# Twelve transformer sub-layers on one core: the layer norm regrouped and drawn into the cross attentions' block

## The chip, the cores and the metric

One NeuronCore of a Trainium2 chip runs the whole program. The metric is the device time of one execution in microseconds (us). The engines are PE (TensorE; PEld is its weight loading), DVE (VectorE), ACT (ScalarE), POOL (GpSimd) and SP (SyncE, which here only issues DMAs).

## The reference

Four layers, each of self attention, cross attention and a feed-forward part, on x of 32 batches x 100 positions x 128 features. Every part has the form below; the cross attentions of layers 0, 1 and 3 attend to 1444 context rows per batch (16, 16 and 8 heads; layer 1 with a mask).

```python
x = x + part(_layernorm(x), ...)            # 12 times; _layernorm: (x - mean) / sqrt(var + 1e-5)
# cross attention, layer 1 (0 and 3 are the same without a mask)
q, k, v = split_heads(queries @ Wq + bq), split_heads(keys @ Wk + bk), split_heads(values @ Wv + bv)
scores = where(mask, -1e15, einsum('bhqd,bhkd->bhqk', q, k) / sqrt(HD))
ctx = einsum('bhqk,bhkd->bhqd', softmax(scores), v)
return ctx.reshape(b, sq, d) @ Wo + bo
# layer 2's self attention: the same on x itself, 16 heads of 8 features, with an ALiBi bias
```

## The kernel before, in words

x lies transposed, features on the 128 partitions, 3200 token columns in eight groups of 400. The parts run as stages s0 to s11, one after another. A stage is a block in which each engine has its own program; engines meet through semaphores, each engine works strictly in its written order, and a barrier ends the block.

**Layer norm** (`layer_norm`, L83) is a block of its own, 17 times. Per group, PE multiplies by a matrix of 1/128 (the mean on all partitions, L117), DVE subtracts (L159), ACT squares (L145), and PE adds the variance of each half group as a band of 8 rows into one 128x200 tile (L126). After the last group comes one square root (L147), one reciprocal (L162), then per group PE spreads the rows back to all partitions (L135) and DVE multiplies (L165). With a gain, ACT then scales each group.

**Cross attention** (`cross_attention`, L477; s1x, s4x, s10x) begins after a norm block s1ln, s4ln, s10ln1 which also loads its weights and first contexts. The start then is:

- Queries, per group: PE projects (L738); the value is split in three bfloat16 parts by ACT (L909), DVE (L1075), ACT (L915), DVE (L1082).
- DVE first clears padding (`cleared`, ten memsets) and, after the queries, half of a key tile `kst[0]` (`filled`, L1100).
- Keys of batch 0, units K0: PE projects (L763), ACT reads (L883) and takes the head part (L868), POOL the rest (L974), ACT the middle part (L872), POOL the low part (L977). V and the keys K1 of batch 1 follow in the order `START`, then the maxima.
- SP writes the query parts to DRAM (`put_queries`, two halves of 1600 columns, L663), reads the queries of batch 0 back in stacked rows (`stack_queries`, L668), writes the key parts (`put_parts`, L647), and reads them stacked (`stack_keys`, L656).
- PE multiplies stacked queries with stacked keys (L756) and DVE takes maxima (L1034 or L1037): the row maximum of each score, 48 units a batch (24 in s10x). Their rounding goes through a PE turn, ACT's `shiftT` (L897) and SP's `place_shift` (L674) into the query rows; only then come the scores (L809), exponentials (L920) and values (L827) of the batch.

A `Ring` plans three PSUM banks for all small units; a bank is used again when its reader is through. Batches then follow at 35 to 40 us each.

**Layer 2's self attention** (`narrow_self_attention`, L1424, s6a) works in 128 steps of four heads. PE makes the scores of a step (L1505, 32 partitions of the array), DVE adds the bias and takes the maximum (L1605, L1608), ACT takes exponentials (L1557), DVE the reciprocal, POOL multiplies (L1547), PE turns the tile (L1512), DVE and ACT copy it by turns (L1613, L1562), and each fourth step PE multiplies with the values (L1522) and makes one projection (`fill`). PE issues scores in pairs at odd steps, each after its bank is free (`t_ready`).

Of the kernel before, what the change touches and what calls it, by code (L numbers as in the profile page):

```python
# [22 lines left out]
TOK = B * S  # L23
GB = 4
# [58 lines left out]
def layer_norm(nc, name, G, src, dst, gain=None, shift=None, loads=(), given=None):  # L83

    HALF, BANDS = GT // 2, 2 * NG  # L90
    ROWS = 128 // BANDS
    with Stage(nc, name) as st:
        mean = [st.ps(f"mean{j}", [128, BANK]) for j in range(2)]
        var = st.ps("var", [128, BANK])
        back = [st.ps(f"back{j}", [128, BANK]) for j in range(2)]
        square = [st.sb(f"square{j}", [128, GT]) for j in range(2)]
        inverse = st.sb("inverse", [128, HALF])
        first = st.sb("first", [128, 1])
        mean_ready, centred, squared, var_ready, std_ready, inverted, spread, normed, scaled = (
            st.sem(n) for n in ("mean_ready", "centred", "squared", "var_ready", "std_ready", "inverted", "spread",  # L100
                                "normed", "scaled"))
        block = st.ctx.enter_context(nc.Block())

        def columns(g):
            return slice(g * GT, (g + 1) * GT)

        @block.sync
        def _(sp):
            for landed, pairs in loads:
                for into, s in pairs:  # L110
                    sp.dma_start(into, s).then_inc(landed, 16)

        @block.tensor
        def _(pe):
            def mean_of(g):
                after(pe, centred, g - 1)
                nc.tensor.matmul(mean[g % 2][:, 0:GT], G["mean_mat"][:, :], src[:, columns(g)],  # L117
                                 start=True, stop=True).then_inc(mean_ready, 1)

            mean_of(0)  # L120
            mean_of(1)
            for g in range(NG):
                pe.wait_ge(squared, g + 1)
                for u in (2 * g, 2 * g + 1):
                    at = (BANDS - 1 - u) * ROWS
                    m = nc.tensor.matmul(var[:, 0:HALF], G["mean_band"][:, at:at + 128], square[g % 2][:, u % 2 * HALF:(u % 2 + 1) * HALF],  # L126
                                         start=(u == 0), stop=(u == BANDS - 1))
                m.then_inc(var_ready, 1)
                if g + 2 < NG:
                    mean_of(g + 2)  # L130
            pe.wait_ge(inverted, 1)
            for g in range(NG):
                after(pe, normed, g - 1)
                for u in (2 * g, 2 * g + 1):
                    m = nc.tensor.matmul(back[g % 2][:, u % 2 * HALF:(u % 2 + 1) * HALF], G["pick"][:, u, :], inverse[:, :],  # L135
                                         start=True, stop=True)
                m.then_inc(spread, 1)

        @block.scalar
        def _(act):  # L140
            nc.scalar.activation(first[:, :], G["eps"][:, :], ACT.Sqrt)
            for g in range(NG):
                act.wait_ge(centred, g + 1)
                after(act, var_ready, g - 1)
                nc.scalar.activation(square[g % 2][:, :], dst[:, columns(g)], ACT.Square).then_inc(squared, 1)  # L145
            act.wait_ge(var_ready, NG)
            nc.scalar.activation(inverse[:, :], var[:, 0:HALF], ACT.Sqrt, bias=G["eps"][:, :]).then_inc(std_ready, 1)  # L147
            if given is not None:
                act.wait_ge(*given)
            if gain is not None:  # L150
                for g in range(NG):
                    act.wait_ge(normed, g + 1)
                    nc.scalar.activation(dst[:, columns(g)], dst[:, columns(g)], ACT.Identity, bias=shift, scale=gain).then_inc(scaled, 1)

        @block.vector
        def _(dve):
            for g in range(NG):
                dve.wait_ge(mean_ready, g + 1)
                nc.vector.tensor_tensor(dst[:, columns(g)], src[:, columns(g)], mean[g % 2][:, 0:GT],  # L159
                                        ALU.subtract).then_inc(centred, 1)  # L160
            dve.wait_ge(std_ready, 1)
            nc.vector.reciprocal(inverse[:, :], inverse[:, :]).then_inc(inverted, 1)  # L162
            for g in range(NG):
                dve.wait_ge(spread, g + 1)
                nc.vector.tensor_tensor(dst[:, columns(g)], dst[:, columns(g)], back[g % 2][:, 0:GT],  # L165
                                        ALU.mult).then_inc(normed, 1)
# [310 lines left out]
def cross_attention(nc, name, G, I, norm, acc, src, H, wq, bq, wk, bk, wv, bv, wo, bo, masked):  # L477
# [70 lines left out]
    with Stage(nc, name) as st:  # L548
# [18 lines left out]
        norm(early)  # L567
# [29 lines left out]
        zps = st.ps("zps", [128, BANK])  # L597

# [26 lines left out]
        def _(sp):  # L625
# [78 lines left out]
            def body(b, j):  # L704
# [9 lines left out]
                if b <= B - 3:  # L714
                    put_parts(b + 2, j)
                    sp.wait_ge(qst_in[j], loaded(b, j, X))
                    sp.wait_ge(shift_step, 6 * (b + 1))
                    stack_queries(b + 2, j)
# [16 lines left out]
        def _(pe):  # L735
# [95 lines left out]
            pe.wait_ge(weights_in, 16 * len(loads))  # L831
# [3 lines left out]
            for unit, _ in START:  # L835
# [27 lines left out]
        def _(act):  # L863
# [63 lines left out]
            act.wait_ge(weights_in, 16 * len(loads))  # L927
# [6 lines left out]
            for unit, reader in START:  # L934
                if reader == "act":
                    ring_unit(-1, 1, unit)
                    if unit == ("K0", 2):
                        head(0, 0)
                    if unit == ("V", 2):
                        mid(0, 0)  # L940
# [30 lines left out]
        def _(pool):  # L971
# [20 lines left out]

            if masked:
                mask(0, 0)
            rest(0, 0)
# [23 lines left out]
        def _(dve):  # L1019
# [64 lines left out]
            link = Link(dve, cleared, CLEARS, 0)  # L1084
            link(nc.vector.memset(spart_all[:, :], 0.0))
            for n in range(3):
                link(nc.vector.memset(kpart[n][:, S2:NCH * KC], 0.0))
            for j in range(2):
                link(nc.vector.memset(v1_all[j][:, :], 1.0))
                link(nc.vector.memset(v1[j][:, NCH - 1, :, :], 0.0))  # L1090
                link(nc.vector.memset(v1[j][0:LAST, NCH - 1, :, d:d + 1], 1.0))
            link.end()
# [6 lines left out]
            link = Link(dve, filled, FILLS, 0)  # L1099
# [1763 lines left out]
```

## Time and profile before

| what | value |
|---|---|
| median of 3 runs (lowest to highest) | 6624.7 us (6621.35 to 6634.77) |
| the profiled execution, its span | 6630.79 us, 6629.1 us |
| PE, DVE, ACT, POOL busy | 6003.4, 4283.8, 3830.2, 1496.8 us |
| mean granted TensorE clock | 0.954 of full |
| DMA | 709 MB, 107 GB/s over the span |

Busy shares are means over unlike stages. What a change in one stage is worth is read from that stage: which wait ends last there. Times in rows are us from the span's start.

### The profile page before, as it was taken

Reading aid. Unit: us, or ns where it says so; the run is one execution under the profiler, and the core shown is the slowest. Engines: PE = TensorE matmul, PEld = TensorE weight load, DVE = VectorE, ACT = ScalarE, POOL = GpSimd, SP = SyncE. Lnnn points to the kernel's source line nnn. Section 1 sums busy time; section 2 is a strip of 40 time slices with the busy share of each in tenths; the row PEclk is TensorE's granted clock in tenths of the full one; section 3 lists DMA queues with packets and bytes.
Section 4 is the critical chain, followed back from the end, with each engine's and each line's share of the span. In section 5 each row is a group of like instructions: output and inputs, shape, how many; then the busy total and the mean of one; then the engine's idle time right before and its main releaser. Section 6 shows DMA issues by size and latency. Waiting matters only on the chain. (4 is left out here: it accounts for less than half of the span.)

```text
span 6629.1 us, 184907 instructions
## 1 busy us (share of the span) xinstructions
PE 6003.4 (91%) x74689; PEld 3825.1 (58%) x74689; DVE 4283.8 (65%) x10040; ACT 3830.2 (58%) x9376; POOL 1496.8 (23%) x1058
## 2 busy tenths in 40 slices
PE   7987999999999988999999999988878997899988
PEld 5654555555655654666666655555646555566664
DVE  6756888888455657777777634575345774666652
ACT  4763767776424654666666644485424774566652
POOL 1221111111101224334443200041011221222211
PEclk9997999999899997999999999878989999899998
DMA  0005556656110006555565311002522001878740
GB/s 27 1 1 164 163 163 174 169 157 169 45 60 14 2 27 184 158 156 158 162 170 159 97 50 37 17 2 79 186 76 75 2 2 51 247 242 243 236 144 14
DMA packets 293180, 709.13 MB, mean 107 GB/s; under 512 B 115354, under 2 KB 146728, under 8 KB 291712
## 3 DMA queue, kind: packets, MB, share of 16 engines
q1 hardware_dynamic: 289280, 689.13, 35.4%
q8 instruction: 581, 9.52, 0.6%
q0 software_dynamic: 3072, 8.46, 0.5%
q14 instruction: 247, 2.02, 0.1%
HBM read 438.82 MB, written 243.08 MB: 103 GB/s over the span
## 5 line engine op out<-in xcount | busy, mean ns | idle before, releaser
L1034 DVE CUSTOM_DVE_ANT_0 s4x_junk<-s4x_ps_ring,s4x_maskb 100x482 f32<-100x482 f32 (+1 forms) x1536 | 929.5, 656 | 274.8 <-PE s4x_ps_ring L756 241.4
L1037 DVE TENSOR_REDUCE s1x_seg_max<-s1x_ps_ring 100x1 f32<-100x482 f32 (+1 forms) x1536 | 909.4, 652 | 174.6 <-PE s1x_ps_ring L756 172.8
L920 ACT ACTIVATE s4x_p<-s4x_ps_sc 128x800 f32<-128x800 f32 x768 | 601.4, 836 | 122.5 <-PE s4x_ps_sc L809 121.4
L920 ACT ACTIVATE s1x_p<-s1x_ps_sc 128x800 f32<-128x800 f32 x768 | 599.0, 836 | 65.4 <-PE s1x_ps_sc L809 64.9
L1037 DVE TENSOR_REDUCE s10x_seg_max<-s10x_ps_ring 100x1 f32<-100x482 f32 (+1 forms) x768 | 460.7, 652 | 246.9 <-PE s10x_ps_ring L756 231.4
L756 PE MATMUL s1x_ps_ring<-s1x_kst,s1x_qmax 48*100 48x482 bf16 (+1 forms) x1536 | 413.4, 401 | 47.3 <-DVE s1x_seg_max L1037 20.7
L756 PE MATMUL s4x_ps_ring<-s4x_kst,s4x_qmax 48*100 48x482 bf16 (+1 forms) x1536 | 342.9, 395 | 21.5 <-DMA s4x_kst<-k_parts 18.0
L827 PE MATMUL s1x_ps_zps<-s1x_p,s1x_v 128*32 128x100 f32 x12288 | 346.4, 254 | 0.0
L827 PE MATMUL s4x_ps_zps<-s4x_p,s4x_v 128*32 128x100 f32 x12288 | 344.1, 252 | 0.3 <-issue 0.3
L920 ACT ACTIVATE s10x_p<-s10x_ps_sc 128x800 f32<-128x800 f32 x384 | 299.3, 835 | 50.7 <-PE s10x_ps_sc L809 50.3
L974 POOL TENSOR_TENSOR s1x_krest<-s1x_k 128x1444 f32<-128x1444 f32 x32 | 93.8, 2932 | 932.9 <-ACT s1x_k L868 932.9
L827 PEld LDWEIGHTS s1x_ps_zps<-s1x_p,s1x_v 128*32 128x32 f32 x12288 | 260.8, 110 | 73.2 <-issue 38.4
L827 PEld LDWEIGHTS s4x_ps_zps<-s4x_p,s4x_v 128*32 128x32 f32 x12288 | 258.8, 110 | 72.9 <-issue 64.9
L430 DVE TENSOR_TENSOR s5f_hid<-s5f_acted,s5f_wt 128x400 f32<-128x400 f32 x256 | 147.5, 576 | 230.2 <-ACT s5f_acted L342 227.1
L809 PEld LDWEIGHTS s4x_ps_sc<-s4x_qst,s4x_kst 51*128 51x128 bf16 x6144 | 231.5, 94 | 110.3 <-issue 1.3
L756 PE MATMUL s10x_ps_ring<-s10x_kst,s10x_qmax 96*100 96x482 bf16 (+1 forms) x768 | 231.8, 389 | 62.2 <-DMA s10x_kst<-k_parts 58.6
L809 PE MATMUL s4x_ps_sc<-s4x_qst,s4x_kst 51*128 51x100 bf16 x6144 | 277.6, 204 | 0.0
L801 PE MATMUL s4x_ps_sc<-s4x_maskbT,ident_bf 64*128 64x400 bf16 x1536 | 270.9, 334 | 0.0
L801 PE MATMUL s4x_ps_sc<-s4x_maskbS,s4x_swap 64*128 64x400 bf16 x1536 | 266.6, 329 | 0.0
L342 ACT ACTIVATE s5f_acted<-s5f_ps_gate,s5f_b 128x400 f32<-128x400 f32 x256 | 151.9, 594 | 196.6 <-PE s5f_ps_gate L272 196.6
L272 PE MATMUL s5f_ps_gate<-xn,s5f_w 128*128 128x400 f32 x576 | 243.6, 505 | 0.7 <-ACT s5f_hid L337 0.7
L297 PE MATMUL s5f_ps_out<-s5f_hid,s5f_w 128*128 128x400 f32 x576 | 242.5, 503 | 0.0
(667 smaller groups left out, 13676.3 us busy)
## 6 DMA issues: line engine op xcount, KB each, us to landing
k_parts<-s1x_k SPq DMA_DIRECT2D x192, 384.0 KB, 6.5
s1x_kst<-k_parts SPq DMA_DIRECT2D x256, 288.0 KB, 4.7
k_parts<-s4x_k SPq DMA_DIRECT2D x192, 384.0 KB, 6.7
s4x_kst<-k_parts SPq DMA_DIRECT2D x256, 288.0 KB, 4.7
k_parts<-s10x_k SPq DMA_DIRECT2D x192, 384.0 KB, 5.3
s10x_kst<-k_parts SPq DMA_DIRECT2D x128, 576.0 KB, 6.1
s7xa_ctx<-in_ctx SPq DMA_DIRECT2D x32, 768.0 KB, 4.2
s1x_ctx<-in_ctxT SPq DMA_DIRECT2D x32, 722.0 KB, 7.2
```

What stands on the lines that cost most here:

```text
L272: m = nc.tensor.matmul(gate_ps[j][:, 0:GT], w1_sb[:, e, parts[c]], x, start=True, stop=True)
L297: nc.tensor.matmul(out_ps[a % 2][:, 0:GT], w2_sb[:, e, c, :], hid[v % 3][:, :], start=start, stop=stop).then_inc(hid_used, 1)
L342: nc.scalar.activation(acted[j][:, :], gate_ps[j][:, 0:GT], ACT.Gelu_apprx_tanh, bias=b1_sb[:, u:u + 1]).then_inc(act_done, 1)
L430: nc.vector.tensor_tensor(hid[v % 3][:, :], src[:, :], wt[a % 2][:, e, :], ALU.mult).then_inc(hid_ready, 1)
L756: m = nc.tensor.matmul(bank[0:S, 0:w], qmax[bj][rows(x, RQ), pair, :], kst[bj][rows(x, RQ), pair, at:at + w], start=True, stop=True)
L801: nc.tensor.matmul(dst, pick[at, :], tile, start=(y == 0), stop=False, skip_group_check=True)
L809: m = nc.tensor.matmul(sc[g % 2][:, y, slot * S:(slot + 1) * S], kst[j][rows(x, RS), pair, c * KC:(c + 1) * KC], qst[j][rows(x, RS), pair, ...
L827: m = nc.tensor.matmul(zps[32 * n:32 * n + 32, quad * S:(quad + 1) * S], v1_all[j][:, at:at + 32], tile, start=(c == 0), stop=(c == NCH - 1))
L920: nc.scalar.activation(p[g % NP][:, :, :], sc[g % 2][:, :, 0:4 * S], ACT.Exp, scale=scale).then_inc(exp_done, 1)
L974: nc.gpsimd.tensor_tensor(krest[:, :], k[:, :], kpart[0][:, 0:S2], ALU.subtract).then_inc(k_used, 1)
L1034: nc.vector.tensor_tensor_reduce(junk[((3 * pair + sg) * X + x) % 2][:, 0:w], bank[0:S, 0:w], maskb[bj][:, at:at + w], 1.0, -3.0e38, ALU.a ...
L1037: nc.vector.tensor_reduce(top, bank[0:S, 0:w], AX.X, ALU.max).then_inc(ring_dve, 1)
```

## The change

1. `norm_programs` replaces the body of the norm. It returns one program per engine. The variance has bands of 16 rows per whole group, in two tiles (groups 0 to 4, groups 5 to 7). The square root of the first tile comes after the fifth square, and the reciprocals, now on 128x400 each, are cut in quarters of 100 columns that DVE does between its subtractions and multiplications. The spread goes through the two mean banks. All 17 norms use it, 14 as blocks of their own.
2. In the three cross attentions the norm's programs run at the head of the attention's own block. PE projects K0 after the fifth variance, ACT reads it and takes the head part after the norm's last root; both clearing jobs go from DVE to POOL, before its first key rest. SP issues the keys' writes first, then only the first 400 query columns, the stacked keys, the stacked queries, and then the other 2800 columns.
3. In s6a PE issues four scores at every fourth step, after all four banks are free.
4. `pick` in the init stage has 8 instead of 16 copies.

```diff
@@ norm_programs
+    ROWS, SPLIT, QUARTER = 16, 5, GT // 4
+    def tensor(pe, middle=None):
+        mean_of(0)
+        mean_of(1)
+        for g in range(NG):
+            pe.wait_ge(squared, g + 1)
+            at = 128 - (g + 1) * ROWS
+            nc.tensor.matmul(var[part(g)][:, 0:GT], G["mean_band"][:, at:at + 128], square[g % 2][:, :], ...)
+            if g + 2 < NG:
+                mean_of(g + 2)
+            if g == 5 and middle:
+                middle()
+        pe.wait_ge(centred, NG)
+        for g in range(NG):
+            pe.wait_ge(inverted, 4 * (part(g) + 1))
+            if g >= 2:
+                pe.wait_ge(normed, g - 1)
+            nc.tensor.matmul(mean[g % 2][:, 0:GT], G["pick"][:, g, :], inverse[part(g)][:, :], ...)
+    def scalar(act, middle=None):
+        for g in range(NG):
...
+            if g == SPLIT:
+                root(0)
+        root(1)
+        if middle:
+            middle()
...
+    def vector(dve):
+        for g in range(SPLIT + 1):
+            centre(g)
+        invert(0, 0)
+        centre(6)
+        invert(0, 1)
+        centre(7)
+        invert(0, 2)
+        invert(0, 3)
+        for g in range(4):
+            multiply(g)
+            invert(1, g)
+        for g in range(4, NG):
+            multiply(g)
...
             def put_queries(half):
-                cols = slice(half * TOK // 2, (half + 1) * TOK // 2)
-                sp.wait_ge(q_low, (half + 1) * NG // 2)
+                cols = slice(GT, TOK) if half else slice(0, GT)
+                sp.wait_ge(q_low, NG if half else 1)
...
-            put_queries(0)
-            put_queries(1)
-            for half in range(2):
-                sp.wait_ge(q_out[half], 96)
-            stack_queries(0, 0)
+            for landed, pairs in early:
+                for into, s in pairs:
+                    sp.dma_start(into, s).then_inc(landed, 16)
             sp.wait_ge(cleared, CLEARS)
             sp.wait_ge(filled, FILLS)
             put_parts(0, 0)
+            put_queries(0)
             for part in range(NPART):
                 stack_keys(0, 0, part)
+            sp.wait_ge(q_out[0], 96)
+            stack_queries(0, 0)
+            put_queries(1)
             sp.wait_ge(qmax_in[0], loaded(0, 0, X))
             copy_queries(0, 0)
             stack_queries(1, 1)
...
@@ cross_attention, PE (ACT's first_keys also ends with head(0, 0), and mid(0, 0) follows its norm)
+            def first_keys():
+                pe.wait_ge(weights_in, 16 * len(loads))
+                for unit, _ in START[0:3]:
+                    ring_unit(-1, 1, unit)
+            norm_tensor(pe, first_keys)
...
@@ cross_attention, POOL (the same lines leave DVE, and so do the ten of `cleared`)
+            link = Link(pool, filled, FILLS, 0)
+            link(nc.gpsimd.memset(kst[0][:, :, 0:S2].bitcast(F32), TWO_ONES))
+            link(nc.gpsimd.memset(kst[0][:, :, S2:NCH * KC], 0.0))
...
+            rest(0, 0)
             if masked:
                 mask(0, 0)
-            rest(0, 0)
...
@@ narrow_self_attention, scores(u)
-                after(pe, t_ready, u - 3)
+                if g == 0:
+                    after(pe, t_ready, u)
...
-            for s in range(-5, STEPS + 3):
-                if s % 2 and s + 5 < STEPS:
-                    scores(s + 5)
-                    scores(s + 6)
+            for s in range(-4, STEPS + 3):
+                if s % 4 == 0 and s + 4 < STEPS:
+                    for g in range(4):
+                        scores(s + 4 + g)
```

## Rows read from the trace of the kernel before

**Rows 1.** The page, part 1: busy time of each engine, its share, instructions.
```profile
PE 6003.4 (91%) x74689; PEld 3825.1 (58%) x74689; DVE 4283.8 (65%) x10040; ACT 3830.2 (58%) x9376; POOL 1496.8 (23%) x1058
```

**Rows 2.** Windows, the three starts: us, busy per engine (instructions), granted clock, DMA share, GB/s.
```profile
503.20:568.20 65.00, 37.50 (x135) 23.63 (x135) 28.29 (x46) 22.57 (x40) 14.87 (x6) 0.82 0.49 170
2446.20:2510.40 64.20, 36.55 (x135) 22.93 (x135) 28.82 (x46) 24.90 (x41) 18.78 (x7) 0.83 0.53 180
5581.70:5646.10 64.40, 38.23 (x134) 24.76 (x135) 28.63 (x46) 30.80 (x49) 14.39 (x5) 0.81 0.49 174
```

**Rows 3.** Timeline, norm s4ln: start, duration, engine, line, operation, count, [idle before].
```profile
2446.27 1.58 PE L117 MATMUL s4ln_ps_mean<-xT,mean_mat 128*128 128x400 f32 x4 [1.50 <-PEq L48]
...
2454.86 0.54 ACT L145 ACTIVATE s4ln_square<-xn 128x400 f32<-128x400 f32 x1 [0.81 <-DVE xn L159]
...
2459.28 0.43 ACT L147 ACTIVATE s4ln_inverse<-s4ln_ps_var,eps 128x200 f32<-128x200 f32 x1 [1.03 <-PE s4ln_ps_var L126]
2459.74 1.40 DVE L162 RECIPROCAL s4ln_inverse<-s4ln_inverse 128x200 f32<-128x200 f32 x1 [2.06 <-ACT s4ln_inverse L147]
...
2461.20 7.86 PE L135 MATMUL s4ln_ps_back<-s4ln_inverse,pick 128*128 128x200 f32 x32 [1.96 <-DVE s4ln_inverse L162]
...
2469.09 0.57 DVE L165 TENSOR_TENSOR xn<-xn,s4ln_ps_back 128x400 f32<-128x400 f32 x1 [0.35 <-PE s4ln_ps_back L135]
```

**Rows 4.** Timeline of PE, the spread of norm s6ln.
```profile
4257.77 6.45 PE L135 MATMUL s6ln_ps_back<-s6ln_inverse,pick 128*128 128x200 f32 x32 [1.95 <-DVE s6ln_inverse L162]
```

**Rows 5.** Timeline of the start of s4x, up to its first maximum.
```profile
2475.90 1.18 DVE L1075 SCALAR_TENSOR_TENSOR s4x_qrest<-s4x_ps_sc,s4x_bias,s4x_q 128x400 f32<-128x400 f32 x2
...
2488.48 2.93 POOL L974 TENSOR_TENSOR s4x_krest<-s4x_k 128x1444 f32<-128x1444 f32 x1 [14.11 <-ACT s4x_k L868]
...
2496.32 4.59 SPq L647 DMA_DIRECT2D k_parts<-s4x_k  x6
...
2503.82 3.58 SPq L656 DMA_DIRECT2D s4x_kst<-k_parts  x8
...
2510.35 0.66 DVE L1034 CUSTOM_DVE_ANT_0 s4x_junk<-s4x_ps_ring,s4x_maskb 100x482 f32<-100x482 f32 x1 [17.90 <-issue]
```

**Rows 6.** Stacked queries s4x_qmax, issues from 2490 to 2512: issue to landing.
```profile
DMA to landing us min/median/max: 2.2/10.9/11.7
```

**Rows 7.** Windows of s4x: query writes; stacked key reads.
```profile
2504.00:2518.00 14.00, 7.94 (x15) 2.09 (x15) 7.65 (x27) 2.69 (x2) 10.88 (x4) 0.50 0.97 176
...
2482.00:2495.00 13.00, 7.59 (x35) 4.30 (x33) 8.76 (x9) 9.75 (x17) 5.00 (x2) 0.99 0.97 378
```

**Rows 8.** Timeline, POOL and ACT, before the first scores of s4x.
```profile
2538.35 3.85 POOL L984 TENSOR_SCALAR s4x_maskb<-s4x_mask 100x1444 bf16<-100x1444 uint8 x1 [18.91 <-DMA s4x_mask<-in_mask]
...
2545.23 1.41 ACT L872 ACTIVATE s4x_k<-s4x_krest 128x1444 bf16<-128x1444 f32 x1 [14.68 <-POOL s4x_krest L974]
```

**Rows 9.** Timeline of SP, the shift of batch 0 in s10x.
```profile
5665.62 0.81 SPq L674 DMA_DIRECT2D s10x_qst<-s10x_shiftT  x1
```

**Rows 10.** Windows of s6a: its loop, and one stretch of it.
```profile
4272.00:4542.00 270.00, 241.84 (x1933) 139.32 (x1932) 202.52 (x477) 226.33 (x1119) 109.06 (x128) 0.73 0.01 1
...
4304.00:4312.00 8.00, 8.00 (x58) 4.54 (x54) 5.94 (x17) 7.38 (x38) 3.47 (x5) 0.50 0.01 2
```

**Rows 11.** Timeline of PE in s6a: scores, four, one, and pairs.
```profile
4272.06 1.47 PE L1505 MATMUL s6a_ps_b<-s6a_kT,s6a_qT 32*100 32x400 f32 x8
4274.26 0.91 PE L1505 MATMUL s6a_ps_b<-s6a_kT,s6a_qT 32*100 32x400 f32 x2 [0.73 <-DVE s6a_t L1605]
...
4307.60 1.66 PE L1505 MATMUL s6a_ps_b<-s6a_kT,s6a_qT 32*100 32x400 f32 x4
...
4316.66 1.66 PE L1505 MATMUL s6a_ps_b<-s6a_kT,s6a_qT 32*100 32x400 f32 x4
...
4409.47 0.92 PE L1505 MATMUL s6a_ps_b<-s6a_kT,s6a_qT 32*100 32x400 f32 x4
```

**Rows 12.** Timeline of the init stage.
```profile
8.09 4.15 DVE L2725 COPY pick<-ident 128x128 f32<-128x128 f32 x16
```

More of the change, by code:

```diff
@@ L83, in layer_norm @@
 def layer_norm(nc, name, G, src, dst, gain=None, shift=None, loads=(), given=None):
-    HALF, BANDS = GT // 2, 2 * NG
-    ROWS = 128 // BANDS
     with Stage(nc, name) as st:
[L93 to L101, printed above, removed]
+        mean, var = ([st.ps(f"{n}{j}", [128, BANK]) for j in range(2)] for n in ("mean", "var"))
@@ L102, in layer_norm @@
+        tensor, scalar, vector, _ = norm_programs(nc, G, st, src, dst, mean, var, gain, shift, given)
         block = st.ctx.enter_context(nc.Block())
-        def columns(g):
-            return slice(g * GT, (g + 1) * GT)
         @block.sync
@@ L114, in _ @@
         def _(pe):
[L115 to L137, printed above, removed]
+            tensor(pe)
         @block.scalar
         def _(act):
-            nc.scalar.activation(first[:, :], G["eps"][:, :], ACT.Sqrt)
@@ L142, in _ @@
[L142 to L153, printed above, removed]
+            scalar(act)
@@ L155, in _ @@
         @block.vector
         def _(dve):
[L157 to L166, printed above, removed]
+            vector(dve)
@@ L597, in cross_attention @@
         zps = st.ps("zps", [128, BANK])
+        norm_tensor, norm_scalar, norm_vector, norm_done = norm_programs(
+            nc, G, st, norm[0], src, [sc[0][:, j, :] for j in range(2)], [sc[1][:, j, :] for j in range(2)], *norm[1:])
         cleared, filled, pads_set = (st.sem(n) for n in ("cleared", "filled", "pads_set"))
@@ L834, in _ @@
             pe.wait_ge(cleared, CLEARS)
-            for unit, _ in START:
+            for unit, _ in START[3:]:
                 ring_unit(-1, 1, unit)
@@ L925, in copy_sums, with first_keys @@
                 nc.scalar.activation(zraw[:, 0:n], zps[:, 0:n], ACT.Copy).then_inc(zraw_done, 1)
-            act.wait_ge(weights_in, 16 * len(loads))
+            def first_keys():
+                act.wait_ge(weights_in, 16 * len(loads))
+                for unit, _ in START[0:3]:
+                    ring_unit(-1, 1, unit)
+                head(0, 0)
+            norm_scalar(act, first_keys)
+            mid(0, 0)
             query_head(0)
@@ L933, in _ @@
             act.wait_ge(cleared, CLEARS)
-            for unit, reader in START:
+            for unit, reader in START[3:]:
                 if reader == "act":
                     ring_unit(-1, 1, unit)
[L937 to L940, printed above, removed]
                     if unit == ("K1", 2):
@@ L1082, in query_low @@
                 nc.vector.tensor_tensor(qpart[2][:, g * GT:(g + 1) * GT], qrest[g % 2][:, :], qpart[1][:, g * GT:(g + 1) * GT], ALU.subtract).then_inc(q_low, 1)
[L1084 to L1092, printed above, removed]
+            norm_vector(dve)
             dve.wait_ge(weights_in, 16 * len(loads))
@@ L2715, in _ @@
             def _(dve):
-                rows = 128 // (2 * NG)
-                link = Link(dve, made, 5 + 2 * NG, 0)
+                rows = 16
+                link = Link(dve, made, 5 + NG, 0)
                 link(nc.vector.memset(G["mean_mat"][:, :], 1.0 / D))
@@ L2723, in _ @@
                 link(nc.vector.tensor_copy(G["ident_bf"][:, :], G["ident"][:, :]))
-                for g in range(2 * NG):
+                for g in range(NG):
                     link(nc.vector.tensor_copy(G["pick"][:, g, :], G["ident"][:, g * rows:g * rows + 1].to_broadcast([128, 128])))
```

72 lines of the change are left out of this document (62 added, 10 removed).

## The prediction, made before the result was known

> **What bounds the kernel now.** I read the page first: PE is busy for 91% of the span [rows 1], but that is a mean over stages, and the change touches no stage in its steady state except s6a. So I looked for stretches in which PE isn't busy, by windows. Three stand out: from the first instruction of the norm to the first maximum of s1x, s4x and s10x, 65.0, 64.2 and 64.4 us in which PE works 37.5, 36.6 and 38.2 us [rows 2]. Then the timeline of one of them, engine by engine, and SP's issues and the DMA rate beside it, because the last wait there is a DMA's. The reader is to see a serial chain: norm to t = 23.4 us (t counts from the norm's first matmul) [rows 3], queries, first key rest at 42.2, key writes at 50.1, stacked key reads at 57.6, first maximum at 64.1 [rows 5]. While the queries are written, from 2482 to 2495, the DMA engines are full at 378 GB/s, and while keys are read stacked, from 2504 to 2518, full at 176 GB/s [rows 7]. s6a is another matter: 270 us with PE busy for 241.8, ACT for 226.3, and a mean granted clock of 0.73 [rows 10], that is, about 54% of it at 1.2 GHz, the rest at 2.4. Where the clock is at 1.2 GHz, PE is busy without a gap (8.00 of 8 us at 0.50) and ACT is not (7.38) [rows 10].
>
> **Part 1, the norm by itself (14 blocks).** DVE's reciprocals grow from one of 1.40 us [rows 3] to eight on 100 columns. Half of 1.40 is 0.70 each, 5.6 us in all. What hides them is the idle time of DVE, which waits for PE and ACT in most of the norm. By step, t from the first matmul: the fifth square ends at 9.1 (2454.86 + 0.54 - 2446.27) [rows 3]; the first root, 400 columns instead of 200, by the length of a square about 0.6, ends at 9.8; DVE's first quarter runs from 9.8 to 10.5, so that the next subtraction comes about 1.0 us later than before. Then square, variance, quarter, subtraction, square and variance lead to the second root at 13.9 to 14.5, where the single root began at 13.0 [rows 3]. But now the first five groups are inverted by 13.7, and their spread need not wait for the second root: it starts at about 13.8, before at 14.9. Multiplications and quarters alternate at some 1.2 us a group until 19.8; then spread and multiply of groups 5 to 7, at 0.85 each, end at about 22.5. Before it was 23.4 (2469.09 + 0.57 - 2446.27) [rows 3]. The gap of 1.96 us before the spread goes, and that gap has a price now: PE then drops to 1.2 GHz, and the spread takes 7.86 us, against 6.45 in s6ln, where it stayed at 2.4 [rows 3, 4]. If the clock dips later in the new norm, when PE waits for multiplications, up to 1.4 us come back. So each norm lies between -0.9 and +0.5 us; I take -0.3, 14 x -0.3 = -4 us, with ends of -13 and +7.
>
> **Part 2, the starts.** Removed from the chain: the barrier between norm and attention and DVE's padding memsets, which together keep the first query rest until t = 29.6, 6.2 us after the norm's last multiplication [rows 3, 5], and above all the order in which the first keys wait for all queries. Added to the norm's chain: three K0 projections in the middle of PE's program, about 2.4 us at full clock; the sixth and seventh variances queue behind them. That takes the end of the norm from 22.5 to some 23.2, no later than before. They also put ctx[0] on PE's path. SP issues it behind ten small loads at some 0.45 us each (8 issues in 3.58 [rows 5]), so at 4.5; 722 KB at 378 GB/s [rows 7] and 2.2 us to land [rows 6] make it 8.7, and PE wants it at 10.6. A later landing would move the norm's end by as much.
>
> The keys: variances end at 14.6, root 15.2, ACT reads K0 until 17 (three times 0.6), head until 18.4 (1.41, as the middle part of rows 8), POOL's rest 2.93 [rows 5] until 21.4, ACT's middle until 22.8, POOL's low until 25.7. POOL has inherited memsets, but it begins them at t = 0 and is wanted at 18.4: the ten took DVE less than 6.2 us [rows 3, 5], and with the key tile I take 11. Key writes go out at 26, before at 50.1: 24 us earlier. From there to the stacked reads 7.5 us (2503.82 - 2496.32) [rows 5], to 33.8 with the 400 query columns behind them.
>
> Now the queue that the stacked queries are moved past. The 176 GB/s stretch is the 8 reads of rows 5, and the stacked queries of batch 1, issued behind them, land after 10.9 to 11.7 us, those issued on an empty queue after 2.2 [rows 6]. So this queue works in order. Before, batch 0's stacked queries went out before the keys, and the first maximum began when the first quarter of the keys had landed, 6.5 us after the issue [rows 5]. Now the queries of batch 0 are issued behind all eight key reads and land some 13 us plus 1 to 2 after these begin: 35 + 13 + 2 = 50, first maximum at 51 instead of 64. The key chain's 24 us and the query chain shrink to 13 us. I take 12.5 in s1x.
>
> Next, SP's `put_queries(1)`: 2800 columns, seven eighths of what took 13 us [rows 7], 11 us of full DMA engines, now sit before the stacked queries and the key writes of batch 1: 50 + 11 + 3 (query copies) + 6 (2.36 MB of key writes at 378 GB/s) = 70 to 71, 20 us after the first maximum. In s1x this hides behind the 48 maxima of batch 0, up to 0.66 each [rows 5], some 30 us. In s4x the mask of batch 1 is loaded behind these keys' stacked reads, and its POOL instruction starts 28.0 us after the first maximum [rows 5, 8]; POOL's rest of batch 2 is behind it, ACT's middle part waits 14.68 us for that [rows 8], and ACT's copy of the shift stands behind the middle part. Now the reads of batch 1 (6 of 8, 10 us) end at 81, the mask starts at 83.5, 32.3 us after the first maximum, and the shift is 4 us later: 13 - 4 = 9 us remain. In s10x there are only 24 maxima, and the shift at 5665.62 [rows 9] hangs by the same chain (head 1.41, rest 2.93, middle 1.41) on the key writes of batch 1, which thus landed at 83.9 - 6.4 = 77.5 and now at 71: 6 us remain. Its norm also has a gain, so that ACT scales eight groups before the middle part, which makes the key writes 3 us later, under the same cover. Sum: -12.5 - 9 - 6 = -27.5 us. The ends are worked out from the same rows: -57 (3 x 19, if the stacked queries landed with the first keys) and -10 (if the queue took about 6 us more from each).
>
> **Part 3, s6a.** Scores use 32 partitions of the array. A pair takes 0.92 us at 2.4 GHz and 1.66 at 1.2, one alone 0.91, four issued at once 1.47 [rows 11]. So four cost what two cost. A round of four steps at 1.2 GHz lasts 9.06 us (4307.60 to 4316.66 [rows 11]); without the second pair 7.4, still above ACT's 226.3 / 32 = 7.1 [rows 10]. At 2.4 GHz ACT and DVE bound, and nothing is won there: 124 us at 7.1 are 17.5 rounds. The other 14.5 rounds share 146 us, 10.1 each, and can win up to 1.66 each: -24 us. The new wait stands on PE for `t_ready` of the step just begun on DVE; queued behind it are the turn of the step before and a projection, and DVE waits for the scores about 1.0 us later, just what four take at 2.4 GHz: 0 to 0.2 us a round, 3 us at most. Against it: PE has less to do, and the clock may lie longer at 1.2 GHz; if it did so throughout, 32 rounds of 10.1 - 1.66 = 8.4 come to 270, nothing won. I take -10 between -24 and +3.
>
> The Trainium skill has a figure for such packing: "TensorE: Matmul & The Clock Gate", Part 3, gives 3.07 for four row tiles against one after another. The four at once of rows 11 show more. By the page's figure a quad would cost a third more than a pair, and this part would be about -7.
>
> **Part 4.** Init: 8 of 16 copies at 4.15 / 16 = 0.26 us [rows 12], -2.1 us, nothing beside it.
>
> **Sum.** -4 - 27.5 - 10 - 2.1 = -43.6 us. The profiled execution took 6630.8 us, 1.7 more than its span and 6.1 more than the median of the runs; 6630.8 - 43.6 = 6587.2, on the scale of the median 6581.
>
> **Rivals.**
>
> - The stacked queries don't wait for all keys (the queue lets small reads through). For it: the spread over 16 engines; against it: 10.9 us in rows 6. Then 3 x 19 instead of 27.5: 6581 - 29.5 = 6551.
> - Only the starts gain. The clock lies at 1.2 GHz in all of s6a (0 instead of -10), and the norms dip at their end (+7 instead of -4): 6581 + 21 = 6602. For it: the spread of s4ln, after PE's pause, runs at the low clock [rows 3, 4]. Against it: in s6a the same work, packed tighter, is no pause.
> - The starts' gain doesn't last: the first batches run into the DMA queue, which carries the same bytes, and the chain catches up. Against it: the DMA engines are half idle in these starts (0.49 to 0.53 [rows 2]). -27.5 becomes about 0: 6608.
> - Slower: the quarters are not hidden. DVE has 8 x 0.7 - 1.40 = 4.2 us more in each of 17 norms, +71 us, if nothing overlaps. It decides from (27.5 + 10 + 2.1) / 17 = 2.3 us a norm on; at the full 4.2 the time is 6581 + 4 + 71 = 6656. Against it: DVE waits in each of its gaps in rows 3 for PE or ACT.
>
> **How the numbers follow.** Chances: forecast 0.60, rivals in this order 0.12, 0.18, 0.06, 0.04. About 0.2% (13 us) is what a measurement of this kernel tells from no change, so faster means below 6611. Faster: 0.60 + 0.12 + 0.17 + 0.03 = 0.92; within: 0.05, from the edges of the second and third rival; slower 0.03. The range 6553 to 6607 holds forecast, first and second rival up to their outer halves; the terms' own ends added would reach further, but they hardly fall together.
>
> **What would show it.** Right: in s1x the first maximum at t = 50 to 52, key writes at 26, and SP's stacked queries landing 11 us or more after their issue; in s10x the shift's issue 5 to 7 us earlier than 84 after the norm's start; standalone norms at 22 to 24 us; quads of 0.9 and 1.7 us in s6a and a loop of 250 to 265 us. Wrong: a first maximum before 46 or after 57; a norm above 25 us; a clock in s6a below 0.6 with a loop of 270 or more; a batch of s1x that is longer in its steady state than before.

## The result, and the profile after

The changed kernel took 6557.7 us (median of 4 runs); its ratio to the kernel before is 0.9893, 95% interval 0.9879 to 0.9907, that is 71 us less on a median of 6628 (23 runs of the kernel before, beside the first experiments); by the four runs of the kernel before that stand beside the result itself, median 6623.0, it is 65 us. The forecast was 0.9934, -43.6 us. On its scale (6623.0 to 6624.7 before) the ratio makes 6552 to 6554, at the lower end of its range, 6553. The sign and the chain were right, the size was 1.5 to 1.6 times the forecast. The profiled execution took 6559.4 us, 71.4 less than the one before.

One trace can't tell whether a stage gained 6 or 10 us: s10x took 843.2 and 853.0 us in two traces of the changed kernel itself. So the table sets means against means, each over the traces of all kernels below in which the part is old or new. A stage reaches from the first matmul of its norm to that of the next.

| part | old (traces) | new (traces) | gain | forecast |
|---|---|---|---|---|
| s1 | 1218.9 (4) | 1206.5 (7) | 12.4 | 12.5 |
| s4 | 1357.3 (4) | 1346.9 (7) | 10.4 | 9 |
| s10x | 852.5 (4; 842.6 to 862.0) | 844.3 (7; 839.8 to 853.0) | 8.2 | 6 |
| s6, with its norm | 303.5 (4) | 279.7 (9) | 23.8 | 10 |
| all other stages, with 13 norms | 2886.7 (2) | 2872.5 (14; 2866.5 to 2877.9) | 14.2 | 4 |
| init, to the first norm | 13.2 | 11.2 | 2.0 | 2.1 |

The gains add up to 71.0, and the two profiled executions differ by 71.4. The three starts, on which the forecast spent most of its working, came within 4 us together (the ranges of s10x overlap, so its own 8.2 is known only to some 5 us); 14 of the missing 27 us lie in s6a and 10 in the other stages with their norms.

Page of the changed kernel, part 1, and windows of the three starts (columns as in [rows 2]), each from the norm's first matmul to the first maximum:

```profile
PE 5931.6 (90%) x74145; PEld 3693.7 (56%) x74145; DVE 4318.1 (66%) x10115; ACT 3839.7 (59%) x9393; POOL 1526.9 (23%) x1094
```
```profile
497.90:549.40 51.50, 37.31 (x103) 18.14 (x103) 22.47 (x41) 23.32 (x41) 27.44 (x18) 0.83 0.57 171
2420.20:2472.60 52.40, 32.91 (x103) 16.19 (x103) 25.68 (x41) 25.88 (x42) 33.69 (x20) 0.91 0.65 176
5518.30:5569.60 51.30, 35.91 (x102) 17.68 (x103) 23.86 (x41) 30.74 (x50) 27.05 (x18) 0.87 0.55 173
```

PE lost 72 us of busy time, as much as the program, though the starts removed none of its work: most of it is s6a. The starts last 51.5, 52.4 and 51.3 us where [rows 2] has 65.0, 64.2 and 64.4.

SP in the start of s4x (the norm's first matmul is at 2420.24), the landing of the stacked queries by the list of DMA issues (KB each, us from issue to landing), and the first maximum:

```profile
2446.13 4.28 SPq L686 DMA_DIRECT2D k_parts<-s4x_k  x6
2450.45 3.92 SPq L702 DMA_DIRECT2D q_parts<-s4x_q  x6
2454.41 4.86 SPq L695 DMA_DIRECT2D s4x_kst<-k_parts  x8
2459.32 0.94 SPq L707 DMA_DIRECT2D s4x_qmax<-q_parts  x2
2460.30 4.82 SPq L702 DMA_DIRECT2D q_parts<-s4x_q  x6
```
```profile
s4x_qmax<-q_parts SPq DMA_DIRECT2D x2, 75.0 KB, 12.1
```
```profile
2472.57 0.66 DVE L1099 CUSTOM_DVE_ANT_0 s4x_junk<-s4x_ps_ring,s4x_maskb 100x482 f32<-100x482 f32 x1 [14.69 <-PE s4x_ps_ring L799]
```

Keys are written at t = 25.9 (forecast 26, before 50.1 [rows 5]), read stacked at 34.2 (35), and the stacked queries, issued behind them at 39.1, land 12.1 us later, where 2.2 were enough on an empty queue [rows 6]. That is the forecast's new last wait: the page of the changed kernel puts 11.4 of the 14.5 us for which PE waits before these products in s4x down to that landing.

```profile
L799 PE MATMUL s4x_ps_ring<-s4x_kst,s4x_qmax 48*100 48x482 bf16 (+1 forms) x1536 | 342.1, 394 | 14.5 <-DMA s4x_qmax<-q_parts 11.4
```

A standalone norm, s7ln: PE's first and last group, and DVE's last multiplication:

```profile
4489.52 1.58 PE L103 MATMUL s7ln_ps_mean<-xT,mean_mat 128*128 128x400 f32 x4 [1.43 <-PEq L48]
...
4508.52 2.60 PE L121 MATMUL s7ln_ps_mean<-s7ln_inverse,pick 128*128 128x400 f32 x6 [0.79 <-DVE s7ln_inverse L153]
...
4511.16 0.57 DVE L157 TENSOR_TENSOR xn<-xn,s7ln_ps_mean 128x400 f32<-128x400 f32 x1 [0.42 <-PE s7ln_ps_mean L121]
```

It ends at 22.2 us (4511.16 + 0.57 - 4489.52). The spread stays at 2.4 GHz: the last three groups take 2.60 us in six records (the profile records each multiplication twice), 0.43 each, where [rows 3] has 32 records of half the columns in 7.86.

s6a: a window of its loop, and its four scores at 2.4 and at 1.2 GHz:

```profile
4237.00:4482.50 245.50, 189.72 (x1930) 117.60 (x1932) 204.34 (x477) 224.91 (x1119) 109.08 (x128) 0.81 0.01 2
```
```profile
4345.44 0.93 PE L1559 MATMUL s6a_ps_b<-s6a_kT,s6a_qT 32*100 32x400 f32 x8 [1.87 <-DVE s6a_t L1659]
...
4464.94 1.67 PE L1559 MATMUL s6a_ps_b<-s6a_kT,s6a_qT 32*100 32x400 f32 x8
```

Four scores cost what a pair cost in [rows 11]. Against [rows 10] PE's busy time falls from 241.8 to 189.7 us, 52 us, more than the 40 or so that 32 pairs of 0.92 to 1.66 us make; the mean clock rose as well, from 0.73 to 0.81.

### The profile page after: what moved, and what is told of

It reads as the page before. It is cut to its first block and busy times, and to the rows that moved or that the text cites. A ratio compares the mean times of both kernels' runs of the same rounds, so it can differ in the third digit from the quotient of the medians.

```text
span 6557.1 us, 183996 instructions
## 1 busy us (share of the span) xinstructions
PE 5931.6 (90%) x74145; PEld 3693.7 (56%) x74145; DVE 4318.1 (66%) x10115; ACT 3839.7 (59%) x9393; POOL 1526.9 (23%) x1094
## 5 line engine op out<-in xcount | busy, mean ns | idle before, releaser
L799 PE MATMUL s4x_ps_ring<-s4x_kst,s4x_qmax 48*100 48x482 bf16 (+1 forms) x1536 | 342.1, 394 | 14.5 <-DMA s4x_qmax<-q_parts 11.4
```

The lines of the kernel that those rows point to most:

```text
L799: m = nc.tensor.matmul(bank[0:S, 0:w], qmax[bj][rows(x, RQ), pair, :], kst[bj][rows(x, RQ), pair, at:at + w], start=True, stop=True)
```

## The experiments

Times are medians, each with its ratio to runs of the kernel before on the same chip and the interval.

### The parts one by one

`norm_alone`: the kernel before with the new `layer_norm`, and nothing else but the smaller `pick`.

> The kernel before with the new norm alone (17 norm blocks of their own, 8 copies of pick in the init stage); the cross attentions and s6a stay as before. The profiles of before and after leave some 19 us to the 14 standalone norms and the blocks behind them, where the forecast had 4. Theory clock: the pause before the spread is gone, the clock stays at 2.4 GHz, and the block behind a norm opens at 2.4 too: 17 x -1.35 = -23, with init -25 us, 6623 becomes 6598. Rival as forecast: only the norm's own steps count, 17 x -0.3 - 2 = -7, 6616, and the rest of the 19 us is scatter between two profiles.

6620.7 us, 0.9987 [0.9978, 0.9996]: -9 us, of which 2 are init. That is about what the steps of the norm give, and under the -23 of the clock theory, whose size is not borne out; its trace has norms of 22.2 us, but others of 23.1 to 24.4 where PE begins the norm at 1.2 GHz.

`gap_filled`: the kernel before with four multiplications that nobody reads.

```diff
+            for _ in range(4):
+                nc.tensor.matmul(back[0][:, 0:GT], G["mean_mat"][:, :], G["pick"][:, 0:4, 0:GT // 4], start=True, stop=True)
             pe.wait_ge(inverted, 1)
```

> The kernel before with its old norm, and four multiplications without a reader put on PE between the last variance and the wait for the reciprocal (4 x 0.42 us at 2.4 GHz, into the bank that the spread writes next). Nothing is taken from the chain of the norm. Theory clock: PE doesn't pause, the spread runs at 2.4 GHz, norms end at 22.0 to 22.5 us instead of 23.4 to 24.2 and the next block opens at 2.4: about -20 us, 6603. Theory order (the early root and the quarters are what gains): nothing, 6623, or up to 2 us more.

6621.8 us, 0.9982 [0.9972, 0.9992], -12 us. Norm s7ln of this kernel, PE's first matmuls, the filled gap and the spread, and DVE's last two multiplications:

```profile
4532.31 1.58 PE L117 MATMUL s7ln_ps_mean<-xT,mean_mat 128*128 128x400 f32 x4 [1.43 <-PEq L48]
...
4545.12 2.85 PE L132 MATMUL s7ln_ps_back<-pick,mean_mat 128*128 128x400 f32 x8
4547.81 6.34 PE L137 MATMUL s7ln_ps_back<-s7ln_inverse,pick 128*128 128x200 f32 x32
...
4553.51 1.25 DVE L167 TENSOR_TENSOR xn<-xn,s7ln_ps_back 128x400 f32<-128x400 f32 x2 [0.36 <-PE s7ln_ps_back L137]
```

The spread starts 0.6 us later than behind an empty gap (t = 15.5; 14.9 in [rows 3]), takes 6.34 us instead of 7.86, and the norm ends at 22.45. Seven norms end so. Work that nobody needs thus buys about as much as the whole regrouping; the two intervals overlap, so the runs don't rank them. Since nothing is taken from the norm's chain here, its gain is that of the clock. How much of the regrouping's own gain is clock and how much is order, no run separates.

`quads_alone`: the kernel before with part 3 of the change.

> The kernel before with the four scores at once in s6a, nothing else. Theory PE's work: a round of four steps loses the 1.3 us that PE spent on its second pair, at both clocks: s6a shorter by 24 us, 6599, alone as within the whole change. As forecast: -10, 6613, if the 24 us of the profile need the shifted clock that the earlier stages leave.

6608.0 us, 0.9967 [0.9956, 0.9978], -22 us; the loop of s6a takes 237.7 us. `pairs_back` is the counterpart: the changed kernel with the old pairs.

> The changed kernel with the old pairs of scores in s6a (waits and issue order of before there); norm, cross starts and init stay changed. It asks what parts 1, 2 and 4 bring together. From single parts: the whole is 0.9893 of before, the four scores alone 0.9967, so the rest would be 0.9926, 6579 on a scale of 6628. The forecast's terms give -4 - 27.5 - 2.1 = -33.6, 0.9949, 6594; the stages of the two profiles add up to about -45, 0.9932, 6583.

6583.4 us, 0.9925 [0.9908, 0.9941], -50 us, and an s6a loop of 265.7 us. The whole and the two halves agree (50 + 22 = 72, each of them known to some 10 us), so the parts add up as far as these runs tell, and s6a doesn't need what the stages before it leave.

### What the four scores save

`quads_twice`: every group of four issued twice.

> The changed kernel with every group of four scores in s6a issued twice in a row (the second four write the same banks again with the same values); waits and issue order stay the changed ones. Theory PE's work: the time of two fours is that of the two pairs before, s6a comes back to 275 to 285 us and the whole to about 6580, with a granted clock near 0.73. Rival waits: what gained is the single wait per four steps and the free stretch behind it; then s6a stays below 263 us and the whole near 6560.

6574.2 us, 0.9926 [0.9912, 0.9939]. Some 14 to 22 of the 24 us come back (14 by the two loops, 17 by the medians, 22 by the ratios). That fits neither theory whole: the clock moved too, and the scores count as ready only after the second issue, so that DVE gets them later. So two kernels put an unread multiplication on PE ahead of each wait for POOL, in the changed kernel:

```diff
             def turn(u):
-                pe.wait_ge(pr_ready, u + 1)
                 after(pe, prT_odd if u % 2 else prT_even, u // 2)
+                nc.tensor.matmul(tps[u % 2][:, 0:200], G["mean_mat"][:, :], src[:, 0:200], start=True, stop=True)
+                pe.wait_ge(pr_ready, u + 1)
```

> The changed kernel; in s6a PE does one multiplication without a reader (200 columns, 0.21 us at 2.4 GHz) before each wait for POOL's product, into the bank that the turn writes next. PE's work per round of four steps goes from 4.3 to 5.1 us at 2.4 GHz, about that of the old pairs (4.9). Theory pauses: the clock falls where PE pauses, so that filled pauses keep it up: mean clock over 0.9 (now 0.81), the loop 230 to 240 us (now 245.5), the whole about 6548. Theory work: PE's own time counts, the loop goes to 258 to 270 us, the whole to 6570 to 6580.

> The same with 400 columns (0.42 us at 2.4 GHz each): 6.0 us of PE's work in a round that ACT limits to 7.0. Theory pauses: clock near 1.0, loop 225 to 240 us, the whole 6540 to 6550. Theory work: at 1.2 GHz a round is then 12 us of PE; with the clock at 0.8 the loop is 290 us or more, the whole 6600.

6564.9 us, 0.9894 [0.9875, 0.9912], and 6571.1, 0.9902 [0.9883, 0.9921]: the clock rose as the theory of the pauses has it, but the gain that it forecast (6548 and 6540 to 6550) didn't come. `pairs_filled` has the old pairs and the 200 columns:

> The kernel with the old pairs in s6a (pairs_back, loop 265.7 us at a mean clock of 0.74) and the unread multiplication of 200 columns before each wait for POOL's product, that lifted the clock of the changed kernel's s6a from 0.81 to 0.95 at an unchanged loop. Theory low clock: pairs cost time only where PE runs at 1.2 GHz; with the clock above 0.9 the loop is 240 to 252 us, the whole 6562 to 6570, although PE has 0.8 us more to do per round. Theory order (one wait per four steps): the loop stays at 262 us or more, the whole 6585 or more.

6560.0 us, 0.9890 [0.9873, 0.9906]. The loops of s6a, from the first score to the last values, in `pairs_back`, `quads_twice`, `s6a_fill200`, `s6a_fill400` and `pairs_filled` (us, busy time of PE, PEld, DVE, ACT, POOL, granted clock, DMA share, GB/s):

```profile
4237.40:4503.10 265.70, 237.37 (x1929) 136.11 (x1932) 202.40 (x477) 226.53 (x1119) 109.30 (x128) 0.74 0.01 2
```
```profile
4239.10:4498.70 259.60, 198.44 (x2189) 119.28 (x2188) 204.45 (x477) 225.03 (x1119) 109.30 (x128) 0.88 0.01 2
```
```profile
4234.80:4480.20 245.40, 210.89 (x2186) 144.87 (x2188) 205.52 (x477) 224.48 (x1119) 109.14 (x128) 0.95 0.01 2
```
```profile
4240.10:4489.30 249.20, 235.81 (x2186) 142.99 (x2188) 205.73 (x477) 225.42 (x1119) 109.39 (x128) 0.99 0.01 2
```
```profile
4239.30:4479.60 240.30, 228.08 (x2189) 146.76 (x2188) 204.13 (x477) 224.75 (x1119) 109.28 (x128) 0.98 0.01 2
```

The reader is to compare the first and the last: the same pairs, PE with more to do, and 25 us less, because the clock went from 0.74 to 0.98. With the clock up, pairs and fours are alike (240.3 and 245.4), ACT is busy for 94% of the loop of `pairs_filled`, and more clock brings nothing (0.81, 0.95, 0.99: 245.5, 245.4, 249.2). Pairs cost time only while PE ran at 1.2 GHz; the fours take out PE's work that was too much there. The order theory has fallen. Open are why the clock of `quads_twice` rose, and how much of its longer loop is the later scores rather than PE's work: no run separates them.

### The starts

`keys_behind`: K0 projected and read behind the norm.

```diff
-            norm_tensor(pe, first_keys)
+            norm_tensor(pe)
+            first_keys()
```
(and the same on ACT)

> The changed kernel with the keys K0 of the three cross attentions projected and read behind the norm instead of during it (still one block, and the order of the queue stays). Theory of the forecast: the key chain sets the first key writes, which go from t = 27.9 to about 35, first maxima from 51.4 to 58 or 59, some +6 in each of three stages, +18 to +20, 6576. Rival: the order of the queue alone made the gain (stacked queries behind keys); then the first maximum stays below 54 and the whole within 5 us of 6557.

6582.2 us, 0.9916 [0.9900, 0.9932]. First maxima at 60.5, 58.3 and 55.9; the three stages of its one trace are 24 us longer than the new means of the table (8.8 + 6.7 + 8.1), its runs by the ratios 15, with an interval of some 14 either way. So of the 31 us of the starts some 15 to 24 hang on the keys during the norm; that the rest is the common block and the order of the queue is not shown by itself.

`rest_first`: `put_queries(1)` ahead of the stacked queries.

> The changed kernel with the other 2800 query columns issued ahead of the stacked queries of batch 0. Theory of a queue in order: the stacked queries land 11 us later, the first maximum of s1x and s4x goes from t = 51.4 and 52.3 to 62 or 63. Rival, small reads pass: it stays at 51 to 53.

One run, 6591.0 us. First maxima at 60.8, 61.4 and 61.7, 9 to 10 us later: in s4x SP issues the stacked queries at 2471.84, at t = 41.5 instead of 39.1, and the maximum waits 23.75 us for its scores.

```profile
2469.00 2.80 SPq L702 DMA_DIRECT2D q_parts<-s4x_q  x6
2471.84 5.90 SPq L707 DMA_DIRECT2D s4x_qmax<-q_parts  x2
...
2491.77 0.66 DVE L1099 CUSTOM_DVE_ANT_0 s4x_junk<-s4x_ps_ring,s4x_maskb 100x482 f32<-100x482 f32 x1 [23.75 <-PE s4x_ps_ring L799]
```

The small reads didn't pass what was ahead of them: the first rival of the prediction is out.

`queries_ahead`: the stacked queries of batch 0 ahead of the stacked keys.

```diff
             put_queries(0)
+            sp.wait_ge(q_out[0], 96)
+            stack_queries(0, 0)
             for part in range(NPART):
                 stack_keys(0, 0, part)
-            sp.wait_ge(q_out[0], 96)
-            stack_queries(0, 0)
```

> The changed kernel with the stacked queries of batch 0 issued ahead of the stacked keys (which thus wait for the 400 query columns to be written). Theory of a queue in order: the queries land about 2 us after their issue at t = 39, the keys begin 3 to 4 us later than now and PE waits for their first quarter only: first maximum at 46 to 47 instead of 51.4. In s1x these 4.5 us last; in s4x and s10x the mask and the key writes of batch 1, which then go out 4 us later, give it back: together -4 to +1. Rival: the 16 engines let small reads pass, so the place in the queue is worth nothing: first maximum later by 3 to 4 us, +10.

6557.5 us, 0.9881 [0.9861, 0.9900], not told apart from the changed kernel. The first maxima move to 44.6, 44.3 and 46.0, 5 to 8 us earlier and a little before the expected 46 to 47, but the shift of batch 0 to 80.1, 88.8 and 74.9 only (84.8, 88.2 and 73.2 in `changed_again`): s1x keeps the gain, s4x and s10x don't, as expected.

`groups_late`: the other query groups one by one, behind the key writes of later batches.

> The changed kernel without the 2800 query columns ahead of batch 1: SP writes one group of 400 columns behind the key writes of each of the batches 2 to 8. Theory of the forecast: those 11 us in the queue cost s4x 4 us (mask of batch 1) and s10x 6 to 7 us (key writes of batch 1), s1x nothing: -8 to -11, 6548. Rival: what remains there is not theirs (the gap from first maximum to the first scores is the work of DVE and PE), and six more short writes a batch stand in SP's way: 0 to +5.

6569.2 us, 0.9901 [0.9883, 0.9919]: the gain didn't come. In s10x the key writes of batch 1 do land 7.5 us earlier (stacked reads of batch 1 issued behind them at t = 59.7 instead of 67.2), but the shift moves by 0.6 us only. In the changed kernel ACT waits there for the keys, with the shift's copy behind them; now it waits for the maxima through PE's turn:

```profile
5585.60 1.41 ACT L917 ACTIVATE s10x_k<-s10x_k 128x1444 bf16<-128x1444 f32 x1 [4.76 <-DMA k_parts<-s10x_k]
```
```profile
5596.17 0.24 ACT L947 ACTIVATE s10x_shiftT<-s10x_ps_ring 24x100 bf16<-24x100 bf16 x1 [4.25 <-PE s10x_ps_ring L816]
```

In s4x the mask of batch 1 does start earlier, 21.9 us after the first maximum instead of 28.5, but the shift is issued at +40.6 instead of +37.0. DVE and POOL there, in the changed kernel and in `groups_late`:

```profile
2505.01 2.91 POOL L1026 TENSOR_TENSOR s4x_krest<-s4x_k 128x1444 f32<-128x1444 f32 x1
...
2505.26 2.70 DVE L1124 CAST s4x_spart<-s4x_shift 100x16 bf16<-100x16 f32 x1
```
```profile
2510.82 3.26 POOL L1043 TENSOR_SCALAR s4x_maskbT<-s4x_mask8T 128x1200 bf16<-128x1200 uint8 x1
2511.01 3.10 DVE L1129 CAST s4x_spart<-s4x_srest 100x16 bf16<-100x16 f32 x1
...
2514.16 3.27 POOL L1044 TENSOR_SCALAR s4x_maskbS<-s4x_mask8S 128x1200 bf16<-128x1200 uint8 x1
2514.36 3.10 DVE L1133 CAST s4x_spart<-s4x_shift 100x16 bf16<-100x16 f32 x1
```

A cast of 1600 numbers lasts until POOL's instruction ends (2511.01 + 3.10 = 2514.11, 2510.82 + 3.26 = 2514.08). Before and after the change it was POOL's key rest that held one cast (1.94 us before, 2.70 after); here the mask, come early, holds two. `mask_behind` makes POOL wait for the shift:

```diff
             def maskT(b, j):
                 ...
+                if b == 1:
+                    pool.wait_ge(shift_step, 6)
```

> The kernel with the query groups spread over the batches (groups_late), and POOL's mask conversion of batch 1 in s4x waits until DVE has made the shift of batch 0. There two casts of DVE, 0.17 us elsewhere, took 3.10 us each, each of them until a mask instruction of POOL ended. Theory (POOL holds up DVE's casts): the casts take 0.17 again, the shift is issued 34 to 36 us after the first maximum instead of 40.6 (36.9 in the changed kernel). Rival (the casts are slow for another reason): they stay at 2 to 3 us, shift at 40.

```profile
2507.94 0.17 DVE L1127 CAST s4x_spart<-s4x_shift 100x16 bf16<-100x16 f32 x1
...
2508.36 0.17 DVE L1131 CAST s4x_spart<-s4x_srest 100x16 bf16<-100x16 f32 x1
...
2509.14 3.24 POOL L1045 TENSOR_SCALAR s4x_maskbT<-s4x_mask8T 128x1200 bf16<-128x1200 uint8 x1 [1.18 <-DVE s4x_spart L1135]
```

One run, 6560.1 us. 0.17 us each, shift issued 34.4 us after the first maximum (2509.65 against 2475.27): shown. The Trainium skill states it on "SBUF — State Buffer", section "SBUF: two separate sides": VectorE and GpSimd share one pair of ports; a GpSimd instruction, or a VectorE instruction that uses both ports or reads two inputs from SBUF, holds the pair until it is through, and the other engine is blocked. The three long casts shown above agree with it: each ends within 0.04 us of POOL's instruction. Which port mode a cast uses, no run here shows.

### A start that is better still

`start_again` has the last three edits together, and `changed_again` is the changed kernel beside it.

> The changed kernel with three things together in the cross starts: stacked queries of batch 0 ahead of the stacked keys (first maximum 44 to 46), the other query groups spread over the batches, and POOL's mask conversion of batch 1 behind the shift of batch 0. Theory of the queue and of the casts: shift in s1x at about 79 (now 85), in s4x at 80 (now 89), in s10x at 70 (now 73.6): -6, -8, -3, 17 us under the changed kernel. Rival: the next waits (keys of batch 1 by POOL and ACT) give it back within the first batches, 0 to -4.

> The changed kernel as it is, beside the two others on the same chip: 6557 on a scale of 6628, ratio 0.989; its cross starts and s6a as in its first profile within 5 us a stage.

6539.9 us, 0.9855 [0.9838, 0.9873], against 6563.1, 0.9888 [0.9870, 0.9906]: 23 us less by the medians, 22 by the ratios; the two intervals overlap a little, so the size is uncertain by some 10 us or more. The shift of batch 0 is issued at 77.7, 82.5 and 65.3 us where `changed_again` has 84.8, 88.2 and 73.2, 21 us in all. (Of `changed_again` itself s10x took 10 us longer than in the first trace, not within the 5 expected.) In s10x neither the earlier queries (74.9) nor the earlier keys (73.0) brought anything alone, because each left the other wait standing; together they bring 8 us. By the medians it beats both kernels.

## Why the prediction was wrong in size

- **What bounds.** Right for the parts that the forecast looked at: the starts are bound by the serial chain, s6a by PE at 1.2 GHz.
- **The starts.** Right by mechanism and size: 31 us against 27.5. First maxima at 51.4, 52.3 and 51.3 (forecast 51), key writes at 27.9, 25.9 and 29.2 (26, and 3 later in s10x), `rest_first` and the 12.1 us show the queue. In s4x one link was named wrongly: the mask of batch 1 starts at +28.5, not +32.3, and the shift waits for DVE's casts behind POOL as well as for ACT's middle part. In s10x the shift came 10.2 us earlier (5591.95, t = 73.6), not 6. It hangs on the key writes of batch 1 as the sum has it, and what is queued ahead of them took less than its 11 + 3 + 6 us. By issue and landing in the trace, the stacked queries landed at t = 50.5, the 2800 query columns 10.1 us later, the query copies 0.9 behind these, and the key writes 5.7 behind the copies, at 67.2 instead of 71. So the copies were mis-sized most: they went through the same queue right behind the columns.
- **s6a, the step that failed most.** "I take -10 between -24 and +3" put the discount on "the clock may lie longer at 1.2 GHz". It went the other way, 0.73 to 0.81 here and 0.84 in `quads_alone`, and the gain was 24 us by the table, 22 by the runs of `quads_alone`. `pairs_filled` shows what the pairs cost: their time at 1.2 GHz. The discount also rested on 8.4 us for a round at 1.2 GHz without the second pair, a remainder of the sum, where its own row gives 9.06 - 1.66 = 7.4. In the changed kernel the rounds with a mean clock under 0.65 took 7.1 to 8.4 us by the starts of their exponentials. That the outer end, -24, is the value measured is partly luck: its sum kept the split of the clock, and that moved. One reading was short too: the row of four scores in 1.47 us, which is to show more than 3.07, makes only 2.5 against 0.91, because it ran at a mean granted clock of 0.63, which the row doesn't show:

```profile
4272.06:4273.60 1.54, 1.46 (x9) 0.42 (x8) 0.69 (x1) 0.00 (x0) 0.00 (x0) 0.63 0.00 0
```

  The 0.93 us of the changed kernel, against 0.91 for one, settle it: 3.9.
- **The norms, the second step that failed.** In a norm that begins at 2.4 GHz the steps came as worked out: quarters between the subtractions, the spread from t = 13.4 (forecast 13.8), an end at 22.2 (22.5), where the old norm ends at 23.4 (once at 22.0, in s6ln, whose spread stayed at 2.4 GHz [rows 4]). The sum itself gave -0.9 a norm; -0.3 was taken, for a dip of the clock that didn't come. Norms that begin at 1.2 GHz end at 23.0 to 24.5, as before. Over the 13 norms of the table's fifth line this makes 9.8 us, 0.75 each, of the 14.2. The other 4 have no cause that is shown; the new traces themselves scatter over 11 us there. `norm_alone` has 7 us by the ratio (interval 1 to 13, without init), so the term stays between 7 and 14. The clock in the blocks behind is no safe part of it. Behind s8ln it is 0.63 and 0.66 with the old norm, and 0.68 to 0.72 in all 14 traces with the new one. Behind s2ln and s5ln it jumps between two values with the new norm, 0.56 to 0.60 in 18 of 28 stretches and 0.70 to 0.73 in 10, where the old norm with its pause has 0.57 to 0.61 in four. The 10 us behind s2ln in the changed kernel, in the same kernel again (`changed_again`), and before:

```profile
1725.30:1735.30 10.00, 9.29 (x67) 8.66 (x68) 0.85 (x2) 1.28 (x1) 0.00 (x0) 0.70 0.01 2
```
```profile
1728.50:1738.50 10.00, 8.72 (x56) 8.76 (x56) 0.51 (x1) 1.28 (x1) 0.00 (x0) 0.59 0.01 2
```
```profile
1746.00:1756.00 10.00, 9.35 (x60) 9.38 (x61) 0.00 (x0) 1.28 (x1) 0.00 (x0) 0.57 0.01 2
```

- **Init.** -2.0, as forecast.
- **The rivals.** All four were out: the queue is in order, s6a gains, the starts' gain lasts to the end of their stages, and the quarters are hidden. The time alone would have pointed at the first of them (6551, measured 6552 to 6554 on that scale); it is out by `rest_first` and the 12.1 us, not by the time.

## What to carry to other kernels

Where PE runs at half its clock, look at what a pause costs in the instructions behind it, and try filling it with work that nobody needs before rewriting the order: the fill in the old norm and in s6a took two or three lines each and bought about as much as the rewrite. Both terms that failed here were worked out from the rows and then cut for a fall of the clock that the rows didn't show at that place: state such a fear as a rival with its own price, and leave the term as it was worked out. In a start, write down the order in which one DMA queue serves its transfers, and put the small one that everybody waits for ahead of the large ones. When a transfer comes earlier, look at what the engine behind it will then run beside: an early mask on POOL cost DVE's shift more than the queue had given. And where two waits end close together, a cure for one of them shows nothing until the other is cured too.

## What the runs showed of the hardware that I had not expected

- In s6a before, PE was busy for 8.00 of 8 us and the granted clock stayed at 1.2 GHz [rows 10]; 128 added multiplications of 200 columns, which nobody reads, lifted the loop's mean from 0.74 to 0.98.
- Four scores on 32 partitions each take 0.93 us together at 2.4 GHz, where one takes 0.91.
- A cast of 100x16 on DVE takes 0.17 us alone and up to 3.10 beside POOL, while DVE's maxima keep to 0.65 us beside POOL's mask instruction (changed kernel, 2501.08 to 2504.93).
- The batches of s10x vary by themselves: its stage took 843.2 and 853.0 us in two traces of the same kernel, so single traces can't weigh a start to better than some 10 us.
